# Attention and routed feed-forward in one kernel: transfers at the front, the route result and the one-hot rows take other places

## The edit

The store and the two loads of the first pieces take places nearer the start of SyncE's list, the second load of qk comes one tile earlier, and the light weights come later. The first products for the maxima begin beside tile 14 and no more beside tile 13, so that 36 and no more 38 of them are in the front. The route result is stored, loaded and turned into keys by items of the schedule, and so are the first two loads and bias additions of the tail, all of which came after the last step. In the tail the one-hot rows are made two at a time beside each output tile, and the numbering stands inside the unit before the last. The constants of the schedule are others, so all lists have a new order.

```diff
-EARLY, BEGUN = 3, 14
+EARLY, BEGUN = 3, 12
-STEP, PACE = 28.0, 31.0
-SOON, LATER, BEHIND = 0.19, 13.7, 1.14
+STEP, PACE = 27.53, 31.86
+SOON, LATER, BEHIND = 0.19, 11.5, 1.84
...
+        ("Vector", "KEY"): [("KEY",)],
+        ("Pool", "NA"): [("NA",)],
+        ("Pool", "CX"): [("CX", u) for u in range(2)],
+        ("Sync", "NA"): [("NA_OUT",), ("NA_IN",), ("XC",)],
...
-            return STEP * (x[1] - 2.4)
+            return STEP * (x[1] - 2.23)
...
-            return STEP * (x[1] - 0.1 + EXPS_OF[x[2:]] / NE)
+            return STEP * (x[1] - 0.37 + EXPS_OF[x[2:]] / NE)
...
-    FRONT_FROM = 13
+    FRONT_FROM = 14
...
-                if t in (2, 6, 11, 16):
-                    load_qk((2, 6, 11, 16).index(t))
+                if t in (2, 5, 11, 16):
+                    load_qk((2, 5, 11, 16).index(t))
                 elif t in (4, 13):
                     load_v(t // 10)
-                elif t == 5:
+                elif t == 10:
                     load_light()
-                elif t in (9, 15, 22):
-                    store_pieces((9, 15, 22).index(t))
-                elif t in (10, 17, 23):
-                    load_pieces((10, 17, 23).index(t), 0)
-                elif t in (12, 18, 24):
-                    load_pieces((12, 18, 24).index(t), 1)
+                elif t in (6, 15, 22):
+                    store_pieces((6, 15, 22).index(t))
+                elif t in (8, 17, 23):
+                    load_pieces((8, 17, 23).index(t), 0)
+                elif t in (9, 18, 24):
+                    load_pieces((9, 18, 24).index(t), 1)
...
+                elif item[0] == "NA_OUT":
+                    store_route()
+                elif item[0] == "NA_IN":
+                    load_route()
+                elif item[0] == "XC":
+                    sp.wait_ge(qk_ps, NE * (NQ - 1))
+                    for u in range(2):
+                        sp.wait_ge(sa_st[u], 64 * 2)
+                        load_c(0, u)
...
-            sp.wait_ge(rz_done, N_ITERS * 4 + 1)
-            sp.wait_ge(th, search_steps(ROUNDS) - 4 + 1)
-            sp.dma_start(na_d, route[:, :]).then_inc(na_st, 16)
-            sp.wait_ge(na_st, 16)
-            sp.dma_start(na_all[:, :, :], ...).then_inc(na_in, 16)
             store_sa(NQ - 1)
...
-            def unit(i, u, more=True):
+            def unit(i, u, more=True, numbers=False):
                 for t in range(4):
+                    if numbers and t == 2:
+                        number_slots()
...
-            number_slots()
-            unit(B - 1, 0)
+            unit(B - 1, 0, numbers=True)
...
+                elif item[0] == "KEY":
+                    keys()
...
+                    if beside is not None:
+                        one_hots(8 * beside + 2 * t, 2)
...
             for i in range(1, B - 1):
                 for u in range(2):
-                    unit(i, u)
-                    one_hots(2 * (i - 1) + u)
+                    unit(i, u, beside=2 * (i - 1) + u)
...
+                elif item[0] == "NA":
+                    found_kth()
+                elif item[0] == "CX":
+                    unit(0, item[1])
```

More of the change, by code:

```diff
@@ L78 @@
 LAG = 0.2
-STEP, PACE = 28.0, 31.0
-SOON, LATER, BEHIND = 0.19, 13.7, 1.14
+STEP, PACE = 27.53, 31.86
+SOON, LATER, BEHIND = 0.19, 11.5, 1.84
 OB = 1
 TENSOR = {"ST": 0.25, "L": 1.75}
-VECTOR = {"TP": 1.17, "MXT": 0.15, "OT": 0.65, "OREC": 0.18, "R": 0.36, "S": 0.8, "ST": 0.2, "SMAX": 1.2, "L": 0.67}
+VECTOR = {"TP": 1.17, "MXT": 0.15, "OT": 0.65, "OREC": 0.18, "R": 0.36, "S": 0.8, "ST": 0.2, "SMAX": 1.2, "L": 0.67, "KEY": 0.9}
 SCALAR = {"P1": 1.1, "RX": 0.5, "R": 0.25}
-GPSIMD = {"SPLIT": 5.5, "MAX": 1.2, "CAUSAL": 0.68, "RA": 1.6, "S": 2.9, "ROUTES": 1.8, "SA": 0.65}
-SYNC = {"LQK": 2.2, "LV": 0.6, "STORE": 2.2, "LOAD": 1.6, "MW": 1.7, "LM": 0.3, "SA": 2.4, "S_OUT": 0.5, "S_IN": 2.5, "BULK": 4.0}
-MOVES = {"LQK": 3.6, "LV": 2.8, "STORE": 3.4, "LOAD": 4.6, "MW": 0.2, "LM": 0.3, "SA": 2.8, "S_OUT": 0.3, "S_IN": 1.5, "BULK": 9.0}
+GPSIMD = {"SPLIT": 5.5, "MAX": 1.2, "CAUSAL": 0.68, "RA": 1.6, "S": 2.9, "ROUTES": 1.8, "SA": 0.65, "NA": 0.3, "CX": 2.5}
+SYNC = {"LQK": 2.2, "LV": 0.6, "STORE": 2.2, "LOAD": 1.6, "MW": 1.7, "LM": 0.3, "SA": 2.4, "S_OUT": 0.5, "S_IN": 2.5, "NA_OUT": 0.5, "NA_IN": 0.5, "XC": 2.0, "BULK": 4.0}
+MOVES = {"LQK": 3.6, "LV": 2.8, "STORE": 3.4, "LOAD": 4.6, "MW": 0.2, "LM": 0.3, "SA": 2.8, "S_OUT": 0.3, "S_IN": 1.5, "NA_OUT": 0.3, "NA_IN": 0.3, "XC": 6.0, "BULK": 9.0}
 LANDS = 1.6
@@ L174, in ready @@
         if engine == "Vector":
+            if kind == "KEY":
+                return latest(done.get(("landed", ("NA_IN",))), after(("Vector", ("C", STEPS - 1, 3, NU - 1))))
             if kind == "SMAX":
@@ L206, in ready @@
         if engine == "Pool":
+            if kind == "NA":
+                return after(("Pool", ("S", ROUNDS - 1)), ("Pool", ("RA", N_ITERS - 1)))
+            if kind == "CX":
+                return done.get(("landed", ("XC",)))
             if kind == "SPLIT":
@@ L219, in ready @@
             return after(("Vector", ("SMAX",)))
+        if kind == "NA_OUT":
+            return after(("Pool", ("NA",)))
+        if kind == "NA_IN":
+            return done.get(("landed", ("NA_OUT",)))
+        if kind == "XC":
+            return latest(after(("Tensor", ("E", STEPS - 2, NE - 1))), done.get(("landed", ("BULK",))))
         if kind == "LQK":
@@ L238, in ready @@
             return done.get(("landed", ("S_OUT",)))
-        return 13 * PACE
+        return 12.09 * PACE
     def due(engine, x):
@@ L243, in due @@
         if kind == "TP":
-            return STEP * (x[1] - 2.5)
+            return STEP * (x[1] - 2.40)
         if kind == "P1":
-            return STEP * (x[1] - 2.4)
+            return STEP * (x[1] - 2.23)
         if kind == "C":
-            return STEP * (x[1] - 1.6 + (NU * x[2] + x[3]) / (4 * NU))
+            return STEP * (x[1] - 1.61 + (NU * x[2] + x[3]) / (4 * NU))
         if kind == "E":
@@ L251, in due @@
         if kind == "PV":
-            return STEP * (x[1] + 0.36 + EXPS_OF[x[2:]] / NE)
+            return STEP * (x[1] + 0.38 + EXPS_OF[x[2:]] / NE)
         if kind == "CAUSAL":
-            return STEP * (x[1] - 0.1 + EXPS_OF[x[2:]] / NE)
+            return STEP * (x[1] - 0.37 + EXPS_OF[x[2:]] / NE)
         if kind == "SPLIT":
-            return STEP * (x[1] - 2.2)
+            return STEP * (x[1] - 2.31)
         if kind in ("STORE", "LOAD", "LQK"):
-            return STEP * (x[1] - 2.1)
+            return STEP * (x[1] - 2.13)
         if kind == "BULK":
+            return STEP * 20
+        if kind == "CX":
             return STEP * 20
@@ L727, in load_bulk, with store_route, load_route, load_c @@
                     sp.dma_start(dst, src).then_inc(wd_in, 16)
+            def store_route():
+                sp.wait_ge(rz_done, N_ITERS * 4 + 1)
+                sp.wait_ge(th, search_steps(ROUNDS) - 4 + 1)
+                sp.dma_start(na_d, route[:, :]).then_inc(na_st, 16)
+            def load_route():
+                sp.wait_ge(na_st, 16)
+                sp.dma_start(na_all[:, :, :], na_d.rearrange("(b g) w -> g b w", g=32)[0].partition_broadcast(P),
+                             allow_slow_non_contiguous=True).then_inc(na_in, 16)
+            xb3 = xf.rearrange("(b t p) e -> b p t e", t=4, p=P)
+            sb3 = sa_d.rearrange("(b t p) e -> b p t e", t=4, p=P)
+            ob3 = of.rearrange("(b t p) e -> b p t e", t=4, p=P)
+            def load_c(i, u):
+                sp.dma_start(sa_in[:, u], sb3[bass.ds(2 * i + u, 1)].rearrange("a p t e -> (a p) t e")).then_inc(c_in[u], 16)
+                sp.dma_start(x_in2[:, u], xb3[bass.ds(2 * i + u, 1)].rearrange("a p t e -> (a p) t e")).then_inc(c_x_in[u], 16)
             for item in order["Sync"]:
@@ L747, in _ @@
                     load_s()
+                elif item[0] == "NA_OUT":
[7 more added lines that the diff above has]
+                        load_c(0, u)
                 elif item[0] == "BULK":
                     load_bulk()
[L751 to L764, removed]
-            sp.wait_ge(rz_done, N_ITERS * 4 + 1)
-            sp.wait_ge(th, search_steps(ROUNDS) - 4 + 1)
-            sp.dma_start(na_d, route[:, :]).then_inc(na_st, 16)
-            sp.wait_ge(na_st, 16)
-            sp.dma_start(na_all[:, :, :], na_d.rearrange("(b g) w -> g b w", g=32)[0].partition_broadcast(P),
-                         allow_slow_non_contiguous=True).then_inc(na_in, 16)
             store_sa(NQ - 1)
@@ L1314, in largest_score, with then, keys @@
                 nc.vector.tensor_reduce(smax[:, :], osb[:, :], AX.X, ALU.max).then_inc(smax_done, 1)
+            hi, lo, score = na_all[:, :, 0], nlo_all[:, :], s_tok[:, :].rearrange("p (b k) -> p b k", k=8)
+            by_batch = lambda y: y.rearrange("p (b k) -> p b k", k=8)
+            wide = lambda y: y.unsqueeze(2).to_broadcast([P, B, 8])
+            def then(ins, n):
+                ins.then_inc(sl, 1)
+                dve.wait_ge(sl, n)
```

(32 more changed lines are left out.)

## The program it belongs to

```python
xn = layernorm(x)                                   # x: (4, 1024, 256)
# attention
y = (xn @ W_qkv + b_qkv).reshape(4, 16, 1024, 48)
q, k, v = split(y, 3, axis=-1)
attn = softmax(q @ k.T * 512 ** -0.5 + causal_mask)
att = (attn @ v).reshape(4, 1024, 256) @ W_out + b_out
# routing
s = xn @ routing_token
for _ in range(50):
    a = 0.1 * log(8) - 0.1 * logsumexp((s + b) / 0.1)
    b = -relu(s + a)
sel = top_k(exp((s + a + b) / 0.1), 256)
out = x + att + ffn_light(xn)                       # gelu, hidden 128
out[sel] += ffn_heavy(xn[sel])                      # gelu, hidden 1024
```

## The kernel as it stood

| | |
|---|---|
| median of three runs | 751.33 us (748.14 to 753.37) |
| the profiled execution: its own time, its span | 752.27 us, 750.6 us |
| busy: TensorE, VectorE, ScalarE, GpSimd | 90%, 74%, 54%, 51% |
| 0 to 60 us: TensorE, VectorE, ScalarE, GpSimd busy | 40.90, 35.24, 17.21, 37.94 us |
| 60 to 100 us | 29.36, 23.22, 7.15, 17.49 us |
| 100 to 200 us | 90.41, 85.73, 48.52, 39.73 us |
| 200 to 300 us | 95.71, 97.00, 75.39, 76.92 us |
| 300 to 400 us | 94.73, 95.79, 71.41, 68.03 us |
| 400 to 500 us | 99.38, 95.72, 74.82, 52.05 us |
| 500 to 600 us | 99.67, 69.81, 72.74, 38.82 us |
| 604 to 615 us | 4.85, 2.04, 2.69, 6.23 us |

### Its profile

One profiled execution on the slowest core, in us unless ns is written; L12 is line 12 of the kernel. 1 busy time (PEld: TensorE's weight loads), 2 busy tenths in 40 slices (PEclk: granted clock), 3 DMA queues, 4 the chain that ended last, 5 costly groups with the idle time before them and its releaser, 6 DMA issues. The chain is left out here.

```text
span 750.6 us, 12455 instructions
## 1 busy us (share of the span) xinstructions
PE 675.5 (90%) x3987; PEld 298.1 (40%) x3987; DVE 552.3 (74%) x1565; ACT 403.9 (54%) x908; POOL 380.5 (51%) x774
## 2 busy tenths in 40 slices
PE   4972989899999999999989999999999969778996
PEld 2641545433333233233223333333333348664755
DVE  4851868899999999999999999999992213634401
ACT  2320212187787876777667777777777632212240
POOL 4678200078788587666677445455443132246203
PEclk9995999999999999999999999999999989989998
DMA  8887687469799798584885773473460415742112
GB/s 273 204 223 147 154 205 187 152 130 177 123 162 143 107 171 165 95 155 83 110 158 89 95 105 62 64 113 63 68 124 4 127 14 172 212 150 84 15 14 29
DMA packets 247057, 92.49 MB, mean 123 GB/s; under 512 B 212992, under 2 KB 232608, under 8 KB 243872
## 3 DMA queue, kind: packets, MB, share of 16 engines
q1 hardware_dynamic: 245456, 89.60, 59.1%
q0 software_dynamic: 1536, 2.10, 1.7%
HBM read 56.65 MB, written 35.01 MB: 122 GB/s over the span
## 5 line engine op out<-in xcount | busy, mean ns | idle before, releaser
L1223 DVE CUSTOM_DVE_ANT_0 ps<-ps,maskrow 128x640 f32<-128x640 f32 (+7 forms) x512 | 375.0, 780 | 39.6 <-PE ps L971 37.6
L843 ACT ACTIVATE strips<-ps 128x512 f32<-128x512 f32 (+1 forms) x608 | 311.9, 576 | 107.1 <-PE ps L997 83.9
L971 PE MATMUL ps<-QTk,QTq 96*128 96x512 bf16 (+3 forms) x768 | 186.9, 332 | 33.5 <-DMA QTk<-pieces_d 16.5
L997 PE MATMUL ps<-QTq,QTk 99*128 99x512 bf16 (+3 forms) x768 | 183.4, 328 | 1.2 <-DMA QTq<-m_d 0.4
L1015 PE MATMUL ps<-strips,vext 128*32 128x512 f32 (+3 forms) x1536 | 161.8, 497 | 0.9 <-DVE oT L1244 0.7
L971 PEld LDWEIGHTS ps<-QTk,QTq 96*128 96x128 bf16 x768 | 50.6, 98 | 185.8 <-DVE mx L1223 141.6
L1643 POOL TENSOR_SCALAR_AFFINE_SELECT strips<-strips 128x512 f32<-128x512 f32 x128 | 79.0, 634 | 62.5 <-ACT strips L843 61.8
L997 PEld LDWEIGHTS ps<-QTq,QTk 99*128 99x128 bf16 x768 | 68.1, 97 | 91.4 <-ACT strips L843 46.4
L939 PE MATMUL ps<-shared,xrT 128*128 128x384 f32 (+1 forms) x256 | 96.6, 510 | 2.7 <-DVE shared L1190 2.6
L1223 DVE DVE_READ_ACCUMULATOR2_ANT mx<- 128x1 f32 x512 | 72.4, 141 | 0.0
L939 PEld LDWEIGHTS ps<-shared,xrT 128*128 128x128 f32 x256 | 47.9, 198 | 30.0 <-issue 5.4
(11 more groups left out here) (145 smaller groups left out, 690.6 us busy)
## 6 DMA issues: line engine op xcount, KB each, us to landing
qkv_d<-shared SPq DMA_DIRECT2D x32, 384.0 KB, 3.4
pieces_d<-pieces SPq DMA_DIRECT2D x64, 192.0 KB, 3.4
qk<-qkv_d SPq DMA_DIRECT2D x64, 128.0 KB, 3.9
QTq<-pieces_d SPq DMA_DIRECT2D x16, 384.0 KB, 5.0
QTk<-pieces_d SPq DMA_DIRECT2D x16, 384.0 KB, 7.7
vext<-qkv_d SPq DMA_DIRECT2D x16, 256.0 KB, 4.8
QTq<-pieces_d SPq DMA_DIRECT2D x16, 256.0 KB, 5.5
QTk<-pieces_d SPq DMA_DIRECT2D x16, 256.0 KB, 8.3
```

The lines of the kernel that those rows point to most:

```text
L843: nc.scalar.activation(dst, src, ACT.Exp, scale=SCALE).then_inc(exp_done, 1)
L971: mm = pe.matmul(psM[:, s, at:at + n], QTq[0:W, f % 3, c * 1024 + qb * P:c * 1024 + (qb + 1) * P], QTk[0:W, f % 3, c * 1024 + k0:c * 1024 ...
L997: mm = pe.matmul(psE[:, (NE * q + j) % ES, k * n:(k + 1) * n], QTk[0:W + 3, q % 3, c * 1024 + kb * P:c * 1024 + (kb + 1) * P], QTq[0:W + 3 ...
L1223: ins = nc.vector.tensor_tensor_reduce(scores, scores, maskrow[:, 1024 - n:1024], 1.0, MASKED, ALU.add, ALU.max, mx[:, f % 2, 8 * c + qb:8 ...
```

## Measured

The kernel now needs 2.7% less time.

| | before | after |
|---|---|---|
| median | 751.86 us (748.14 to 753.37, 4 runs) | 731.52 us (727.58 to 735.55, 4 runs) |
| the profiled execution: its own time, its span | 752.27, 750.6 us | 727.58, 725.9 us |
| first product for the row maxima | 70.41 us | 58.01 us |
| row maxima of the second group complete | 162.1 us | 151.3 us |
| last row output of the steps | 605.2 us | 592.2 us |

The ratio is 0.973, with a 95% interval of 0.9695 to 0.9764, a gain of 20.3 us by the medians. The profiled execution of after is the fastest of its four, so the spans differ by 24.7 us. By the table they divide into 10.8 us up to the second row maxima, 2.2 us in the steps behind, 8.7 us in the first part of the tail, 2.6 us in the middle of it and 0.4 us in the rest.

The account below looks back on a forecast made before the run. It took the steps as filled by TensorE and VectorE, with time lost at their two ends: 9 (front) + 6 (route result) + 3 (one-hot rows) = 18 us off 751.3, giving 733 us, between 723 and 745.

Parts of the forecast that it names:

- The front gives 9 us: Before the steps: earlier store and loads start the first product 11 us earlier; less 1 and 1, 9 us remain.
- The steps should start that much earlier: Front into steps: since later stores and loads hang on tile numbers, the front's 9 us should pass to the steps' start.
- The route result handled within the steps was to give 6 us: End of the steps: with first bias additions also done there, VectorE's 7.6 us and TensorE's 6.4 us waits go: 6 us.
- The one-hot rows spread beside tiles: Tail: the numbering's 4.1 us wait goes; 3 us gained, since part of the same VectorE work lies between output tiles.
- Two ring units fewer beside tiles cost about 1 us: Front: two fewer first products for the row maxima beside tiles cost about 1 us later, taken off the front's gain.
- The new order of the steps I count as zero, plus or minus 6 us: Steps in the middle: their changed order counted as no gain or loss, within 6 us either way.
- Nothing was to be won inside the steps: Middle steps: TensorE and VectorE both over 90% busy, so 0 us gained inside; time is lost at the two ends.
- A new order by which TensorE or VectorE waits over 1.7 us more in each of the 16 steps: Rival in the steps: 27 us of added waits eat the gain, ending at 760 us; chance of slower 0.05.

## Review

### Why the prediction was right, and which steps of it missed

The forecast was 733 us with a range of 723 to 745, and the kernel took 731.5. The main cause of the gain is the earlier store and loads of the first pieces: with these places in SyncE's list changed and every other engine's list left as it was, the kernel took 739.8 us against 750.05, half of the 20.3 us gained. The pieces had been ready at 40.9 us, but their store was issued at 48.3 and the second load at 63.1; in the changed kernel the store goes at 39.6 and that load at 48.1, and TensorE's wait of 16.50 us for them is gone. The route result handled within the steps is the second: with that part alone the kernel took 743.1 us against 750.9. With the third part alone, the one-hot rows beside the output tiles, it took 750.06 against 750.93. The medians give 10.2, 7.8 and 0.9 us, 18.9 in all, of the 20.3.

- "The front gives 9 us": alone it gave 10.2. In the changed kernel the first product came at 58.0 us, where about 59 was forecast. One transfer issue that nobody had counted, the load of a small weight vector, held SyncE there for 5.50 us, and with it a qkv store; TensorE then waited 1.22 and 3.79 us for VectorE, which did not undo the gain.
- "The steps should start that much earlier": with only SyncE's places changed the second row maxima came 12.9 us earlier and the last row output 10.8 us earlier; in the changed kernel the second row maxima came 10.8 us earlier. The step held.
- The route result handled within the steps was to give 6 us: it gave 7.8. The wait of 6.4 us was counted, but not the granted clock: it was 1.00 before the wait, 0.57 in the 5 us behind it, and 0.77 over the stretch. Without the wait it stayed at 1.00, and TensorE's busy time there fell from 8.63 to 6.30 us. The term was too small by the clock.
- The one-hot rows spread beside tiles were to give 3 us, from a wait of 4.1 us: by the traces 2.6 to 2.7 us, by the time 0.9 us with an interval that reaches from a gain of 3.5 to a loss of 0.5. The size is near in the traces, but the path was wrong. TensorE's waits for VectorE, 4.1 us before the numbering and three times about 1.2 us beside the one-hot rows, went, but in the changed kernel it waits 5.6 us for loads of sa_d, which was 1.1 us, and 3.0 us for VectorE's additions. Its idle time in this part of the tail is 10.4 us before and 10.3 in the changed kernel. What fell is its busy time, from 51.7 to 49.2 us, at a granted clock of 1.00 and no more 0.95.
- "Two ring units fewer beside tiles cost about 1 us" (36 and no more 38 of the first products in the front) was wrong with the old constants, where they cost 22.6 us: 762.4 us with the front's new places and two products fewer, 739.8 with the places alone. The products are only moved, and VectorE's busy time is nearly the same (398.1 and 396.1 us over the steps), but the schedule is made from another starting point, and in its lists TensorE and VectorE wait for one another about twice as long. What they cost with the new constants no run shows by itself.
- "The new order of the steps I count as zero, plus or minus 6 us" came out near zero only because two large terms cancel. With the whole change but the old constants the kernel took 749.9 us, so the new constants bring 18 us there; the constants alone, with nothing else changed, cost 8 us (757.9 against 750.05). Each change of the order alone thus moved the time by 8 to 23 us, where 6 us were allowed for all of it. The forecast gave no reason why such terms should cancel. That they did, because the change brings constants that suit its front, was luck for the forecast.
- Nothing was to be won inside the steps, since both TensorE and VectorE are over 90% busy there: little was won there, 2.2 us, but the reason does not hold. VectorE was busy for 89% of the steps before, and for 70% from 500 to 600 us. And with the same work, the stretch from the second row maxima to the last row output took 440.9 us in the changed kernel, 443.1 before and 464.1 with the front's part changed alone, two products fewer included. Of the 21.0 us between the last two, 8.8 are more idle time of TensorE and 12.2 are longer busy time at a granted clock of 0.96 instead of 1.00.
- A new order by which TensorE or VectorE waits over 1.7 us more in each of the 16 steps was named as the way to 760 us. It nearly came about with the old constants: these 21.0 us are 1.3 us a step, and that kernel took 762.4 us. More than half of it came through the clock and not as waits.

Not settled is which places of the lists cause the mutual waits, and which of the constants repairs them; none was varied by itself.

### What to carry to other kernels

When a queue issues in order, compare the time at which data is ready with the time at which its store is issued: here 7.4 us lay between them for the store and more for the loads behind it, and other places in one list were worth 10.2 us. Where lists are made at build time by a greedy schedule from estimates, do not count a change of their input as a small term before it is measured: keep the lists fixed to measure the part, and fit the constants anew with it. Here the same constants cost 8 us with one front and brought 18 with another. When one wait is taken from a loop, read the next one in line (here the load of sa_d) before summing, and compare TensorE's busy time too, since the clock can hold the rest of the gain.

### What the runs showed of the hardware that was not expected

With the front's places and two products fewer changed alone, the lower clock made more of the loss in the steps than the waits themselves: 12.2 of 21.0 us. In that kernel TensorE stood 5.4 us in short waits, 1.3 us at most, during the last group of products for the maxima, and this stretch had a mean granted clock of 0.75, a mix of the full 2.4 GHz and the lower level of 1.2 GHz. (Columns: stretch, length, busy time and instructions of TensorE, of its weight loads, of VectorE, ScalarE and GpSimd, granted clock, share of the DMA engines, GB/s.)

```profile
542.50:570.30 27.80, 22.36 (x120) 6.98 (x118) 24.96 (x73) 9.44 (x26) 8.11 (x21) 0.75 0.22 27
```

The same group before, where 187 matmuls and not 120 lie in the stretch and TensorE stood 0.25 us, kept the full clock:

```profile
537.10:563.80 26.70, 26.45 (x187) 8.51 (x187) 26.14 (x80) 19.54 (x48) 11.80 (x30) 1.00 0.48 97
```

Nor does the list alone decide it. Before, in the step that ends at 397.2 us, four stretches run so:

```profile
379.00:383.00 4.00, 3.55 (x23) 1.18 (x15) 2.98 (x11) 3.17 (x8) 3.43 (x6) 1.00 0.78 154
383.00:387.00 4.00, 3.01 (x19) 1.13 (x17) 3.97 (x12) 2.93 (x9) 3.08 (x11) 1.00 1.07 178
387.00:391.00 4.00, 3.16 (x25) 0.77 (x24) 3.98 (x11) 0.01 (x1) 3.92 (x9) 1.00 0.88 251
391.00:397.20 6.20, 5.82 (x47) 1.67 (x46) 6.07 (x20) 5.88 (x13) 3.96 (x7) 1.00 0.66 70
```

The kernel with only SyncE's front changed issues the same matmuls 13.0 us earlier, with the same busy times and the same short waits (0.22, 0.71 and 0.84 us), and then falls to the lower level of 1.2 GHz:

```profile
366.00:370.00 4.00, 3.55 (x23) 1.18 (x15) 2.99 (x11) 3.17 (x8) 3.45 (x6) 1.00 0.79 150
370.00:374.00 4.00, 3.01 (x19) 1.13 (x17) 3.97 (x12) 2.93 (x9) 3.08 (x11) 1.00 1.03 172
374.00:378.00 4.00, 3.16 (x15) 0.58 (x14) 3.85 (x11) 0.00 (x0) 3.92 (x9) 0.66 0.92 258
378.00:382.00 4.00, 4.00 (x23) 0.84 (x22) 2.38 (x5) 1.98 (x6) 0.55 (x1) 0.50 0.05 14
```

The whole step took 32.6 us and not 30.4. That is as much as the 2.1 us by which its steps were longer than those of before, so a difference of 2 us between two such kernels can be the clock's alone. The Trainium skill (TensorE: Matmul & The Clock Gate, section "Part 1: The HAM clock gate") says that the chip's look at TensorE's activity runs free and does not start with the kernel, so that the same kernel is slowed differently from run to run; this pair of traces agrees with it, with 2.2 us between two passes over the same matmuls with the same waits before them.

In the kernel before, the store of the route result to HBM, 1 KB, and the load that reads it back took 2.9 us from the issue of the store (607.27) to that of the load (610.17), which waits for the store, and 3.7 us from there to VectorE's first use (613.86). The Trainium skill (DMA: Bandwidth & Descriptors, section "Anatomy of one DMA — SWDGE (gpsimd) path") puts about 2 us of any transfer, on GpSimd's path, for the most part into the confirmation that the last byte has landed, whatever the size. The 2.9 us of a store on SyncE's queue are of that order; how they divide, no run here shows.
